# Four graph layers on one core: the target's x2 held by a backward scan, one step semaphore, and a new order in the first node pass

**Trace summary.** One profiled execution on the slowest core, in us unless ns is written; L12 is line 12 of the kernel. 1 busy time (PEld: TensorE's weight loads), 2 busy tenths in 40 slices (PEclk: granted clock), 3 DMA queues, 4 the chain that ended last, 5 costly groups with the idle time before them and its releaser, 6 DMA issues. The chain is left out here.

```text
span 5425.9 us, 89833 instructions
## 1 busy us (share of the span) xinstructions
PE 3817.4 (70%) x18148; PEld 2617.9 (48%) x18148; DVE 4279.1 (79%) x15413; ACT 2751.8 (51%) x6062; POOL 4087.3 (75%) x4306
## 2 busy tenths in 40 slices
PE   3666666666567777777667678888888876555566
PEld 3666666644333333335545455555555544323333
DVE  6878788787789999995444479999999989766679
ACT  2555555543345555553222257777777764333344
POOL 5777777748756777647777779999999987777763
PEclk9888888888988888887676799999999998777778
DMA  3777777757523333203333334454455424333330
GB/s 124 252 251 252 250 253 255 249 164 228 188 81 94 102 102 102 70 15 61 54 56 54 51 85 170 171 175 172 170 174 174 170 75 106 100 90 97 91 88 21
DMA packets 511781, 737.45 MB, mean 136 GB/s; under 512 B 97994, under 2 KB 225784, under 8 KB 511722
## 3 DMA queue, kind: packets, MB, share of 16 engines
q1 hardware_dynamic: 427050, 613.00, 35.1%
q0 software_dynamic: 84672, 123.90, 9.7%
HBM read 367.76 MB, written 360.69 MB: 134 GB/s over the span
## 5 line engine op out<-in xcount | busy, mean ns | idle before, releaser
L523 PE MATMUL bank<-ident,arena 128*128 128x128 f32 (+1 forms) x4840 | 823.1, 318 | 1353.8 <-POOLq L659 605.8
L523 PEld LDWEIGHTS bank<-ident,arena 128*128 128x128 f32 (+1 forms) x4840 | 636.5, 161 | 1594.8 <-issue 1518.0
L623 POOL DMA_INDIRECT arena<-state,index_now x784 | 942.6, 1202 | 300.5 <-issue 207.1
L516 ACT ACTIVATE arena<-arena,shift,rstd 128x128 f32<-128x128 f32 x1540 | 626.4, 483 | 273.6 <-DVE shift L501 273.6
L475 POOL TENSOR_TENSOR rstd<-var,half_neg 128x8 f32<-128x8 f32 (+1 forms) x320 | 466.4, 1458 | 273.5 <-DVE var L461 158.4
L769 POOL DMA_INDIRECT arena<-in_x_dram,index_now x392 | 421.0, 1074 | 238.8 <-POOL index_now L764 171.1
L448 DVE BATCH_NORM_STATS2 stats<-arena 128x6 f32<-128x128 f32 x2580 | 533.7, 277 | 56.9 <-ACT arena L803 34.0
L968 DVE BATCH_NORM_STATS2 bank<-arena 128x6 f32<-128x128 f32 x2532 | 540.7, 282 | 0.0
L638 POOL DMA_INDIRECT state<-arena,put_now x392 | 422.8, 1079 | 114.8 <-issue 109.3
L647 POOL DMA_INDIRECT readout<-arena,add_now x196 | 334.2, 1705 | 75.4 <-issue 56.5
L899 POOL TENSOR_TENSOR arena<-arena,n_beta 128x512 f32<-128x512 f32 x211 | 269.1, 1275 | 106.4 <-DVE rstd L1005 93.5
(11 more groups left out here) (252 smaller groups left out, 10218.9 us busy)
## 6 DMA issues: line engine op xcount, KB each, us to landing
state<-arena SPq DMA_DIRECT2D x588, 256.0 KB, 3.1
readout<-arena SPq DMA_DIRECT2D x198, 256.0 KB, 2.3
arena<-in_x_dram SPq DMA_DIRECT2D x196, 256.0 KB, 2.9
arena<-readout SPq DMA_DIRECT2D x196, 256.0 KB, 2.7
arena<-state SPq DMA_DIRECT2D x196, 256.0 KB, 2.9
out_dram<-arena SPq DMA_DIRECT2D x196, 256.0 KB, 3.1
arena<-goes_on SPq DMA_DIRECT2D x98, 256.0 KB, 4.1
x_at_src<-arena SPq DMA_DIRECT2D x98, 128.0 KB
```

What stands on the lines that cost most here:

```text
L516: last = act.activation(tiles(to)[k], tiles(of)[k], ACT.Identity, bias=shift[:, c:c + 1], scale=rstd[(u - ago + 1) % 2][:, c:c + 1])
L523: last = pe.transpose(to[0:width, k * P:(k + 1) * P], of[:, k * width:(k + 1) * width], ident[:])
L623: pool.indirect_dma_start(out=ring[(u + 2) % 4][:, k * P:(k + 1) * P], out_offset=None, in_=table, in_offset=bass.IndirectOffsetOnAxis(ap= ...
```

**Old kernel.**

| | before |
|---|---|
| median of 3 runs | 5427.05 us |
| profiled execution, its own time | 5427.59 us |
| its span in the trace | 5425.9 us |
| TensorE matmul, busy share | 70% |
| VectorE (DVE) | 79% |
| ScalarE (ACT) | 51% |
| GpSimd (POOL) | 75% |
| DMA, mean rate | 136 GB/s |
| granted TensorE clock, mean | 0.862 |

**Task.**

```python
edge_index = jnp.stack([src, dst])
x = _layernorm(x + _L0_gnn_ref(x, ...), axis=-1)   # segment_max over dst of [x_i, x_j - x_i] @ W.T + b
x = _layernorm(x + _L1_gnn_ref(x, ...), axis=-1)   # attention over dst, with a loop at each node
x = _layernorm(x + _L2_gnn_ref(x, ...), axis=-1)
x = _layernorm(x + _L3_gnn_ref(x, ...), axis=-1)   # mean of messages over dst, update MLP

# the third layer
h = jnp.tanh(x @ W_sim + b_sim)
weights = jax.nn.sigmoid((h @ w_vec + b_vec)[:, 0])
row, col = (edge_index[0], edge_index[1])
msg = x[col] * weights[col][:, None]
readout = jax.ops.segment_sum(msg, row, num_segments=x.shape[0])
prompts = jax.nn.relu(readout @ W1 + b1) @ W2 + b2
return x + prompts
```

**Change tried.** The second edge pass also stores x2 of the edges' targets in the order of the edges (`dst2`; the last edge of each target has the true value). The third edge pass goes through the groups from the end, loads these rows, turns them on TensorE, and a backward scan on VectorE holds the value of a target's last edge over all its edges; the gathers by `dst` are gone. TensorE turns the held rows back, and ScalarE, not VectorE, scales them by the gate. Five step semaphores per pass become one, on which a step waits for a multiple of five. The gathers lose their bounds check. In the first node pass the root comes from ScalarE with a Newton step on VectorE in place of a power on GpSimd; ScalarE norms three tiles of x1 and VectorE one; x is loaded when both have read it; there is one step more.

```diff
     looped = steps // UNROLL * UNROLL
-    with eng.Fori(0, looped - UNROLL + 1, UNROLL) as i:
+    with eng.Fori(0, ALL * (looped - UNROLL) + 1, ALL * UNROLL) as i:
         for u in range(UNROLL):
-            body(i + u, u)
+            body(i + ALL * u, u)
     for t in range(looped, steps):
-        body(t, t % UNROLL)
...
-def await_step(eng, t, step_sems):
-
-    for s in step_sems:
-        eng.wait_ge(s, t + 1)
+        body(ALL * t, t % UNROLL)
+
+
+def await_step(eng, due, step_done):
+
+
+    eng.wait_ge(step_done, due + ALL)
...
-                await_step(sp, t, every)
+                await_step(sp, t * ALL, step_done)
+                for s in freed:
+                    sp.wait_ge(s, t * ALL + ALL)
...
                         pool.indirect_dma_start(
                             out=ring[(u + 2) % 4][:, k * P:(k + 1) * P], out_offset=None, in_=table,
-                            in_offset=bass.IndirectOffsetOnAxis(ap=index_now[u % 2][:, at:at + 1], axis=0),
-                            bounds_check=N - 1, oob_is_err=False).then_inc(gathered.add(u % 2), 16)
+                            in_offset=bass.IndirectOffsetOnAxis(ap=index_now[u % 2][:, at:at + 1],
+                                                                axis=0)).then_inc(gathered.add(u % 2), 16)
...
-                    sp_program(sp, every, "na", NODE_GROUPS, [(0, x, load_rows(v["x"]))],
-                               [(0, [zeros] * 4, load_rows(readout)), (2, x1, load_rows(tables[0])),
-                                (7, x2, load_rows(tables[1])), (2, halves, place_half)], STEPS, *RANGE)
+                    sp_program(sp, step_done, "na", NODE_GROUPS, [(0, x, load_rows(v["x"]))],
+                               [(0, [zeros] * 4, load_rows(readout)), (3, x1, load_rows(tables[0])),
+                                (8, x2, load_rows(tables[1])), (2, halves, place_half)], STEPS, *RANGE,
+                               freed=(x_read_act, x_read_dve))
...
-                        await_step(pool, t, every)
-                        ln_power(pool, 2 * K, u).then_inc(rstd_ready, 1)
+                        await_step(pool, t * ALL, step_done)
...
-                    def body(t, u):
-                        await_step(act, t, every)
-                        act.wait_ge(x1t_out, t + 1)
+                    act.sem_inc(step_done, 1)
+
+                    def norm_tile(to, of, k, at, u):
+                        c = at * K + k
+                        return act.activation(tiles(to)[k], tiles(of)[k], ACT.Identity,
+                                              bias=shifts[(u - 1) % 2][:, c:c + 1],
+                                              scale=rstd[(u - 1) % 2][:, c:c + 1])
+
+                    def body(t, u):
+                        await_step(act, t, step_done)
+                        for k in range(K - 1):
+                            last = norm_tile(x1[(u - 2) % 4], x[(u - 2) % 4], k, 0, u)
+                        last.then_inc(x_read_act, ALL)
+                        act.wait_ge(var_ready, t + ALL)
+                        act.activation(root[:, 0:C], var[0][:, 0:C], ACT.Sqrt).then_inc(root_ready, ALL)
+                        for k in range(K):
+                            norm_tile(x2[(u - 7) % 4], y1[(u - 7) % 4], k, 1, u)
+                        act.wait_ge(x1t_out, t + ALL)
                         act.activation(x1t[u % 2], b_x1t[:], ACT.Copy)
-                        act.wait_ge(shift_ready, t + 1)
-                        ln_apply_act(act, x2[(u - 6) % 4], y1[(u - 6) % 4], 1, u, 1)
-                        act.wait_ge(h_out, t + 1)
-                        act.activation(hr[u % 2], b_h[:], ACT.Relu, scale=1.0 - OUT_SLOPE).then_inc(act_step, 1)
+                        act.wait_ge(h_out, t + ALL)
+                        act.activation(hr[u % 2], b_h[:], ACT.Relu, scale=1.0 - OUT_SLOPE).then_inc(step_done, 1)
...
-                    def body(t, u):
-                        await_step(dve, t, every)
+
+                    def body(t, u):
+                        await_step(dve, t, step_done)
+                        k = K - 1
+                        dve.tensor_scalar(tiles(x1[(u - 2) % 4])[k], tiles(x[(u - 2) % 4])[k],
+                                          rstd[(u - 1) % 2][:, k:k + 1], shifts[(u - 1) % 2][:, k:k + 1],
+                                          ALU.mult, ALU.add).then_inc(x_read_dve, ALL)
+                        dve.scalar_tensor_tensor(gap2[:, 0:C], gap[:, 0:C], 0.25, gap[:, 0:C], ALU.mult, ALU.mult)
+                        dve.drain()
+                        dve.scalar_tensor_tensor(var[0][:, 0:C], spread[:, 0:C], 1.0 / D, gap2[:, 0:C], ALU.mult,
+                                                 ALU.add).then_inc(var_ready, ALL)
+
+                        dve.tensor_tensor(y1[(u - 5) % 4], hr[(u - 1) % 2], b_lin[(u - 1) % 2][:], ALU.add)
                         ln_stats(dve, x[u % 4], 0)
+                        dve.wait_ge(root_ready, t + ALL)
+                        dve.reciprocal(inverse_root[:, 0:C], root[:, 0:C])
+                        dve.drain()
+                        dve.tensor_tensor(product[:, 0:C], var[0][:, 0:C], inverse_root[:, 0:C], ALU.mult)
+                        dve.scalar_tensor_tensor(early[:], mean2[(u - 1) % 2][:, 0:C], -0.5, inverse_root[:, 0:C],
+                                                 ALU.mult, ALU.mult)
                         ln_stats(dve, y1[(u - 5) % 4], 1)
                         dve.drain()
-
-                        ln_means(dve, 2 * K, u)
-                        dve.wait_ge(rstd_ready, t + 1)
-                        ln_shift(dve, 2 * K, u, 1).then_inc(shift_ready, 1)
-                        ln_gap_squared(dve, 2 * K)
-                        ln_apply(dve, x1[(u - 1) % 4], x[(u - 1) % 4], 0, u, 1)
-                        dve.drain()
-                        ln_sum(dve, 2 * K, u)
-
-                        dve.tensor_tensor(y1[(u - 4) % 4], hr[(u - 1) % 2], b_lin[(u - 1) % 2][:],
-                                          ALU.add).then_inc(dve_step, 1)
-
+                        dve.scalar_tensor_tensor(factor[:, 0:C], product[:, 0:C], -0.5, inverse_root[:, 0:C],
+                                                 ALU.mult, ALU.mult)
+                        ln_means(dve, C, u)
+                        dve.drain()
+                        dve.scalar_tensor_tensor(rstd[u % 2][:, 0:C], factor[:, 0:C], 1.5, inverse_root[:, 0:C],
...
-                               [(2, to_late, lambda pair, b: pair)], STEPS, *RANGE)
+                               [(2, to_late, lambda pair, b: pair), (11, d2, load_edges(dst2))], STEPS, *RANGE)
...
-                    sp_program(sp, every, "l2", GROUPS, [(3, source, load_mask("source"))], [], STEPS, *RANGE)
+                    sp_program(sp, step_done, "l2", GROUPS,
+                               [(0, rows, from_end(load_edges(dst2))), (1, holds, from_end(load_mask("holds"))),
+                                (4, source, from_end(load_mask("source")))], [], STEPS, *RANGE)
 
                 @block.gpsimd
                 def _(pool):
 
 
-                    pool_program(pool, every, "l2", GROUPS, [(xd, tables[1], dst_index)], (5, summed, readout),
+                    pool_program(pool, step_done, "l2", GROUPS, [], (6, summed, readout),
                                  STEPS, *RANGE, add_index=add_now)
...
-                    def body(t, u):
-                        await_step(act, t, every)
-                        act.activation(xd_late[(u - 1) % 4], xd[(u - 1) % 4], ACT.Copy)
-                        act.wait_ge(xd_out, t + 1)
-                        act.activation(xdt[u % 2], b_xd[:], ACT.Copy)
-                        act.wait_ge(hidden_out, t + 1)
+                    act.sem_inc(step_done, 1)
+
+                    def body(t, u):
+                        await_step(act, t, step_done)
+                        act.wait_ge(hidden_out, t + ALL)
                         act.activation(hidden[u % 2][0:H, :], b_hidden[0:H, :], ACT.Tanh, bias=col["b_sim"][:])
-                        act.wait_ge(gate_out, t + 1)
+                        act.wait_ge(back_out, t + ALL)
+                        for k in range(K):
+                            act.activation(tiles(msg[u % 2])[k], tiles(b_back)[k], ACT.Copy,
+                                           scale=gate[(u - 1) % 2][:, k:k + 1])
+                        act.wait_ge(gate_out, t + ALL)
                         act.activation(gate[u % 2][:], b_gate[:, 0:K], ACT.Sigmoid, bias=col["b_vec"][:])
-                        act.wait_ge(sum_out, t + 1)
-                        act.activation(summed[(u - 4) % 4], b_sum[:], ACT.Copy).then_inc(act_step, 1)
+                        act.wait_ge(sum_out, t + ALL)
+                        act.activation(summed[(u - 5) % 4], b_sum[:], ACT.Copy).then_inc(step_done, 1)
...
-                        await_step(dve, t, every)
+                    for buf in held:
+                        dve.memset(buf, 0.0)
```

(123 more changed lines are left out.)

280 lines of the change are left out of this document (137 added, 143 removed).

**Forecast.** Each pass costs its steps times the slowest engine's chain, GpSimd's in both rebuilt passes. Gains of 125, 95 and 30 us sum to 250 us less, near 5177 us; predicted 5170 us, 5080 to 5240 in 8 of 10 cases.

**Effect.** Change in run time: -7.1%.

The changed kernel takes 5040.2 us, the median of 4 runs (5036.62 to 5040.58). The ratio to the kernel before is 0.9286, with a 95% interval of 0.927 to 0.9302: 387 us less. The forecast was 5170 us, with a range of 5080 to 5240 us; the time lies 40 us under it. The profiled execution took 5040.58 us with a span of 5038.9 us; GpSimd's busy share fell from 75 to 68%, VectorE's rose from 79 to 84%.

What follows compares the result with a forecast made beforehand.

Steps and rivals of the forecast that it cites:

- GpSimd sets the third edge pass, and the wait for the landing of the scatter-adds remains: Third edge pass: without gathers, scatter-adds still wait to land; step 13.2 to 10.6 us, 49 steps times 2.6 us, 125 us.
- The power holds up the first node pass: First node pass: GpSimd's power sets the 5.2 us step; without it about 4.7 us, 203 times 0.5 us, 95 us gained.
- The load of x: First pass: load held until x has been read could come late and stretch the step by 0.5 us; part of slower case.
- One wait in place of five: Start of some 640 steps: one semaphore wait replaces five, put at 0.05 us each, 30 us gained.
- The gathers without bounds check: Gathers: dropping the check put at nothing; shorter gathers in the last pass could add a little.
- The added store of the second edge pass: Second edge pass: the extra store costs nothing, since it is off the path.
- The way to a slower kernel: Scatter-add landing leaves third pass at 13.2 us and late x load stretches first pass's step: about 5530 us; slower 0.04.

**Why the forecast had the direction right and the size too small.**

The main cause is that GpSimd lost work which set the step of two passes. In the third edge pass it no longer issues four gathers a step. Putting them back alone, into buffers that nobody reads, makes that pass 161.6 us longer, of the 168.6 us that the change took off it, and takes the kernel from 5040.2 to 5209.55 us. In the first node pass it no longer computes the power for the root: an idle power put back alone takes the kernel to 5154.07 us, and the pass gives back 108.5 of 150.5 us. One step semaphore in place of five comes third: five waits put back alone cost 102 us, spread over all passes, which is more than the change gained by it (below). The gathers' bounds check comes fourth, with 26 us when it is put back alone. The four sum to 411 us, 24 us more than the 387 us gained, so they are no exact split.

What failed in the forecast is the size of its terms. The largest miss is the first node pass: its new step was put at 4.7 us and its gain at 95 us; SyncE, and neither of the chains that the forecast had added up, ended the step at 4.43 us, and the gain was 150.5 us. The third edge pass was put at 125 us and gave 168.6 us. The single wait was put at 30 us over all passes and the missing bounds check at nothing; the four passes that were not rebuilt gained 61.1 us together.

- **GpSimd sets the third edge pass, and the wait for the landing of the scatter-adds remains: right; the gain was mis-sized,** 125 for 168.6 us. The old step was put at 13.2 us, by counting gathers in a stretch that also held the first steps, which have no scatter-adds yet (152 gathers, but 130 scatter-adds). By VectorE's records in the steady part, a step takes 14.28 us before (2531.9 to 2988.9 us, 32 steps) and 10.04 us after (2360.2 to 2731.7 us, 37 steps), where 10.6 us was forecast. Over the whole pass, with its first and last steps, the mean falls from 13.06 to 9.70 us. GpSimd's 0.94 us wait after its copy of the indices was left out of the gathers' price. Of the 6.5 us between two groups of scatter-adds before the change, 2.7 us stay as GpSimd's wait for the landing.

- **The power holds up the first node pass: right; the new step was mis-sized.** It was put at 4.7 us, from chains on VectorE and ScalarE; the step fell from 5.19 to 4.43 us. (203 times 0.5 us are also 101.5 and not 95 us.) VectorE's new small operations were priced at about 0.2 us each; they start 0.08 to 0.26 us apart, and its whole chain takes 4.1 us, ScalarE's 3.9 us. So neither sets the step. The load of x, which waits until x has been read, was named as a danger that would stretch the step by 0.5 us. It does set the step, for SyncE ends last, but it costs 0.16 us: with the load after the step's stores the step falls from 4.43 to 4.27 us and the kernel to 5014.23 us. With the power put back the step stays 0.23 us under the old one; GpSimd's timeline accounts for that by its shorter gathers (0.18 us) and a shorter wait after its copy (0.06 us).

- **One wait in place of five: mis-sized.** It was put at 0.05 us a step, 30 us, with no row behind the 0.05 us. The second node pass, where nothing else was changed, gives 21.2 us for 210 steps between the two kernels, 0.10 us a step. Five waits put back alone cost 102 us, 0.19 us a step in the first node pass and 0.15 us in the second, so by the second node pass this run overstates the gain by half; why is open.

- **The gathers without bounds check: wrong.** They were put at nothing in the sum, with the remark that shorter gathers in the last pass could add a little. In the last pass GpSimd issues eight gathers a step and the other engines wait for it, so 61 ns a gather became 21 us there.

- **The added store of the second edge pass: right, as far as the runs show.** That pass got shorter, by 7.9 us, and with five waits back it got 8.2 us longer; little is left for the store to have cost. The pass without the store was not run.

- **The way to a slower kernel** was named as scatter-adds that leave the third edge pass at its old step. It did not come: the landing stayed about as it was (a median of 3.5 us before, 3.7 us after).

**What to carry to other kernels.**

Read a step's length from steady steps of one complete record, not from a count in a stretch with the ramp in it. When the engine that sets a step loses work, look for what its work hid (here the landing of the scatter-adds) and for who ends last next (here SyncE, held by a wait ahead of its stores, and cheaply mended by their order). In a kernel of many short steps, what every engine does once a step to wait for the others deserves a price from an idle gap of the trace and not a guess: here one wait in place of five was worth 0.1 us a step.

**What the runs showed of the hardware that was not expected.**

- In a run with four idle additions of 128x512 a step on GpSimd, VectorE's comparison of a 128x512 tile with a scalar took 1711 ns on average, and 503 ns without the additions. The Trainium skill, page "SBUF — State Buffer", section "Who interferes with whom", says that such an operation can take a port pair that VectorE shares with GpSimd, and that the one that comes second blocks for the whole instruction. The rows fit that: the comparison takes 1.2 us longer, and the four additions of a step took 4.59 us, 1.15 us each. They do not show the ports themselves.
- TensorE's granted clock, as a mean of a stretch that lies between its two levels (0.5 for 1.2 GHz, 1.0 for 2.4 GHz), rose in the two rebuilt passes: from 0.85 to 0.99 in the first node pass and from 0.74 to 0.87 in the third edge pass. With the power put back it was 0.85 in the first, with the gathers put back 0.79 in the second. In the other four passes, which also got shorter, it stayed within 0.01. In the changed kernel's first node pass SyncE and not TensorE ended the steps, so the clock did not make the gain there.
- A scatter-add of 128 rows took 1.54 us of GpSimd at best and up to 2.44 us, both in the changed kernel's third edge pass; a gather of as many rows without bounds check took 0.94 to 1.03 us there when the gathers were put back. The bounds check made a gather of the last pass 61 ns longer (1107 for 1046 ns in the mean).
